# Root early, `u` late, and small steps moved between engines in the second phase of a fused two-layer kernel

**Profile.** The page is one execution under the profiler, slowest core; times in us unless marked ns, Lnnn a source line. Parts: engine busy times, 40 slices in busy tenths (PEclk is TensorE's granted clock), DMA queues, the critical chain, the costliest instruction groups (busy, mean ns, idle before and its releaser), DMA issues.

```text
span 1410.3 us, 26184 instructions
## 1 busy us (share of the span) xinstructions
PE 1216.0 (86%) x8688; PEld 504.3 (36%) x8688; DVE 1164.5 (83%) x2518; ACT 945.8 (67%) x1638; POOL 831.3 (59%) x1068
## 2 busy tenths in 40 slices
PE   1789999999999999999999999558989989989963
PEld 0223333333333333333333323224455545545542
DVE  2868999999999999999998996443898888899764
ACT  1268788878878788787887778445666575665630
POOL 5304636646646746656565465444678787777664
PEclk7589999999999999999999999778999999999976
DMA  1121111111101101101100100000000000000000
GB/s 54 46 82 43 34 37 43 35 36 43 40 30 44 41 28 43 43 28 40 43 31 29 36 12 2 0 0 1 1 16 9 8 8 16 8 8 16 8 8 22
DMA packets 52516, 37.87 MB, mean 27 GB/s; under 512 B 8864, under 2 KB 51744, under 8 KB 52384
## 3 DMA queue, kind: packets, MB, share of 16 engines
q1 hardware_dynamic: 52384, 36.22, 8.0%
HBM read 6.31 MB, written 4.19 MB: 7 GB/s over the span
## 4 chain that ended last, share of the span: by engine, by line
PE 41%; DVE 19%; POOL 14%; issue 13%; ACT 8%; SPq 3%; DMA 0%; POOLq 0%; ACTq 0%; DVEq 0%
PE bank L201 9%; PE bank L182 9%; DVE neg_max L487 8%; PE bank_pair L744 5%; PE bank_pair L169 4%; PE bank L228 3%; SPq L633 3%; PE bank L210 3%; ACT probs L377 2%; PE bank L235 2%; PE bank_pair L804 2%; POOL probs L1173 2%; PE bank L752 1%; DVE y_q L468 1%; POOL x_all L1167 1%
## 5 line engine op out<-in xcount | busy, mean ns | idle before, releaser
L487 DVE TENSOR_REDUCE neg_max<-bank_pair 128x2 f32<-128x1024 f32 x512 | 610.7, 1216 | 87.9 <-PE bank_pair L169 85.8
L377 ACT ACTIVATE probs<-bank 128x512 f32<-128x512 f32 x1024 | 569.3, 598 | 165.4 <-PE bank L182 163.0
L182 PE MATMUL bank<-q_stack,k_stack 50*128 50x512 bf16 x1024 | 352.2, 387 | 30.5 <-ACT probs L377 22.8
L201 PE MATMUL bank<-probs,v_pad 128*32 128x256 f32 x4096 | 331.7, 394 | 0.4 <-issue 0.2
L169 PE MATMUL bank_pair<-k_stack,q_stack 48*128 48x512 bf16 x1024 | 292.0, 395 | 34.4 <-DMA k_stack<-k_parts 18.0
L182 PEld LDWEIGHTS bank<-q_stack,k_stack 50*128 50x128 bf16 x1024 | 79.4, 93 | 274.5 <-ACT probs L377 234.1
L201 PEld LDWEIGHTS bank<-probs,v_pad 128*32 128x32 f32 x4096 | 83.0, 108 | 166.8 <-issue 160.3
L744 PE MATMUL bank_pair<-probs,w_gates 128*128 128x512 f32 x256 | 122.5, 624 | 0.8 <-ACT f_bf L334 0.8
L744 PE MATMUL bank_pair<-probs,w_grow 128*128 128x512 f32 x128 | 75.3, 719 | 32.2 <-ACT probs L909 30.1
L559 POOL TENSOR_SCALAR tiny<-mv_b 128x4 f32<-128x4 f32 x16 | 4.0, 252 | 163.7 <-DVE mv_b L52 163.7
L514 POOL TENSOR_TENSOR q_rest<-q_rest,q_parts 128x512 f32<-128x512 f32 x16 | 20.2, 1266 | 119.3 <-ACT q_rest L323 119.3
(11 more groups left out here) (246 smaller groups left out, 2287.7 us busy)
## 6 DMA issues: line engine op xcount, KB each, us to landing
q_stack<-q_parts SPq DMA_DIRECT2D x384, 32.0 KB
k_stack<-k_parts SPq DMA_DIRECT2D x384, 32.0 KB
x_all<-in_z_dram SPq DMA_DIRECT2D x16, 256.0 KB, 3.1
out_dram<-x_all SPq DMA_DIRECT2D x16, 256.0 KB, 2.3
q_stack<-max_rows SPq DMA_DIRECT2D x64, 8.0 KB
w_gates<-in_w_gates_dram SPq DMA_DIRECT2D x1, 512.0 KB, 3.7
w_in<-in_w_in_dram SPq DMA_DIRECT2D x1, 256.0 KB, 2.7
w_grow<-in_w_grow_dram SPq DMA_DIRECT2D x1, 256.0 KB, 3.9
```

The lines of the kernel that those rows point to most:

```text
L182: nc.tensor.matmul(st_ps[h][:, :], k_stack[par][rows, p, c * P:(c + 1) * P], q_stack[par][rows, p, :], start=True, stop=True).then_inc(s[" ...
L201: mm = nc.tensor.matmul(acc[32 * g:32 * g + 32, cols], v_pad[bpar][:, kc, 4 * a + g, :], probs[:, at + g, cols], start=(t == 0 and kc == 0 ...
L377: nc.scalar.activation(probs[:, 4 * (n % RING) + g, :], st_ps[g % 2][:, :], ACT.Exp, scale=SCALE)\
L487: nc.vector.tensor_reduce(neg_max[j // 4][:, c, j % 4, :], score_ps[c % 2][:, :, :], AX_X, ALU.max, negate=True).then_inc(s["max_read"], 1)
```

**Timings so far.**

| | us |
|---|---|
| median of 3 runs | 1412.35 (1409.59 to 1415.34) |
| the profiled execution | 1412.17 |
| its span | 1410.3 |
| PE (TensorE matmul) busy | 1216.0 (86%) |
| DVE (VectorE) busy | 1164.5 (83%) |
| ACT (ScalarE) busy | 945.8 (67%) |
| POOL (GpSimd) busy | 831.3 (59%) |
| mean granted TensorE clock | 0.942 of full speed |

**Computes.**

```python
xn = rmsnorm(x); z = xn @ W_in.T; gate, xc = split(z); xc = causal_conv4(xc)
forget, inp = split(xc @ W_gates.T + b_gates)
alpha = exp(-8 * softplus(forget_base) * sigmoid(forget))
beta  = sqrt(1 - alpha ** 2 + 1e-6)
xs    = beta * sigmoid(inp) * xc
h     = linear_recurrence(alpha, xs)            # h[t] = alpha[t] * h[t-1] + xs[t]
x = x + gelu(gate) * h @ W_out.T
x = x + (gelu(mgate) * mx) @ W_shrink.T         # mgate, mx = split(rmsnorm(x) @ W_grow.T)
# then: experts by argmax of the logits, gate = 1 / sum(exp(logits - max)),
# position in the expert below the capacity, y normalized over the features, residual
```

**Modification.**

- ScalarE: after the square of alpha come one minus the square (it was GpSimd's) and the root, both ahead of the tanh of the input gate; an explicit load of the table set `gelu_and_others` follows the root, and one of `exp_and_others` the last Gelu; the four activations that make `zx` (residual for the output product) move to the end of the round.
- VectorE: `u` moves from ahead of the statistics of x3 to behind them; the count of the chosen experts moves ahead of them; three small steps of the routed variance (square of the gate, times variance, plus epsilon) leave.
- GpSimd: gets those three steps, loses one minus; the product `gh` is made in two halves.
- TensorE: the output product runs over the halves of `gh` in the outer loop, so that the first half's 4 products need only the first half of `gh`.

The diff, without most of the renumbering of semaphore counts (`route_step` 8 to 5 per batch, `rs_y_step` 2 to 5, `gh_ready` 1 to 2):

```diff
@@ -778,9 +778,13 @@
             b = i - 2
-            wait(pe, s["gh_ready"], b + 1)
             wait(pe, s["xh_ready"], b)
-            natural(bank_o, gh, w["out"], s["wout_ps"])
+            for k in range(2):
+                wait(pe, s["gh_ready"], 2 * b + k + 1)
+                for c in range(C):
+                    mm = nc.tensor.matmul(bank_o[:, c * D:(c + 1) * D], gh[:, k, c * P:(c + 1) * P], w["out"][:, k, :],
+                                          start=(k == 0 and c == 0), stop=(k == 1), skip_group_check=True)
+            mm.then_inc(s["wout_ps"], 1)
         if live(i, -3):
@@ -858,6 +862,8 @@
                   scale=consts["k_half"][:, n:n + 1]).then_inc(s["alpha_ready"], 1)
+        if live(i, -1):
+            b = i - 1
             wait(act, s["alpha_ready"], 2 * (b + 1))
@@ -867,14 +873,13 @@
             b = i - 1
-
-            wait(act, s["rs_x2_step"], 5 * (b + 1))
-            wait(act, s["t_ready"], b - 1)
-            wait(act, s["xn2_ready"], b - 1)
-            for c in range(C):
-                A(zx[(par + 1) & 1][:, c * D:(c + 1) * D], x_all[:, b, c * D:(c + 1) * D], ACT.Identity,
-                  bias=rs_x2[(par + 1) & 1][:, 3, c:c + 1], scale=rs_x2[(par + 1) & 1][:, 1, c:c + 1])\
-                    .then_inc(s["z3_ready"], 1)
+            wait(act, s["sq_ready"], b + 1)
+            A(beta, beta, ACT.Copy, bias=1.0, scale=-1.0).then_inc(s["om_ready"], 1)
+        if live(i, -1):
+            b = i - 1
+            wait(act, s["om_ready"], b + 1)
+            A(beta, beta, ACT.Sqrt, bias=consts["tiny"][:, 0:1]).then_inc(s["beta_ready"], 1)
+        nc.scalar.preload_act_table_set("gelu_and_others")
         if live(i, -1):
@@ -898,10 +903,6 @@
                 .then_inc(s["conv_init"], 1)
-        if live(i, -1):
-            b = i - 1
-            wait(act, s["om_ready"], b + 1)
-            A(beta, beta, ACT.Sqrt, bias=consts["tiny"][:, 0:1]).then_inc(s["beta_ready"], 1)
         if live(i, -2):
@@ -914,8 +915,19 @@
             wait(act, s["gate_ps"], i + 1)
-            wait(act, s["gh_ready"], i - 1)
+            wait(act, s["gh_ready"], 2 * (i - 1))
             A(gate_g[par], pair0[:, :, :], ACT.Gelu).then_inc(s["gate_ready"], 1)
+        nc.scalar.preload_act_table_set("exp_and_others")
+        if live(i, -1):
+            b = i - 1
+
+            wait(act, s["rs_x2_step"], 5 * (b + 1))
+            wait(act, s["t_ready"], b - 1)
+            wait(act, s["xn2_ready"], b - 1)
+            for c in range(C):
+                A(zx[(par + 1) & 1][:, c * D:(c + 1) * D], x_all[:, b, c * D:(c + 1) * D], ACT.Identity,
+                  bias=rs_x2[(par + 1) & 1][:, 3, c:c + 1], scale=rs_x2[(par + 1) & 1][:, 1, c:c + 1])\
+                    .then_inc(s["z3_ready"], 1)
 
@@ -993,23 +1005,31 @@
             b = i - 4
-            q, at = s["route_step"], 8 * b
+            q, at = s["route_step"], 5 * b
             wait(dve, s["exps_ready"], b + 1)
...
             b = i - 4
-            q, at = s["route_step"], 8 * b
+            q, at = s["route_step"], 5 * b
             wait(dve, q, at + 4)
+            wait(dve, s["rs_y_step"], 5 * b)
             nc.vector.reciprocal(top[:, 3, :], top[:, 2, :]).then_inc(q, 1)
-        if live(i, -4):
-            b = i - 4
-            q, at = s["route_step"], 8 * b
-            wait(dve, q, at + 5)
-            TT(top[:, 4, :], top[:, 3, :], top[:, 3, :], ALU.mult).then_inc(q, 1)
         if live(i, -3):
...
             scaled(t, chunk(t), stats["t"][1], rs["t"][:, 1, :], s["tn_ready"])
+        if live(i, -4):
+            b = i - 4
+            qc, atc = s["count_step"], 2 * b
+            wait(dve, qc, atc)
+            nc.vector.tensor_reduce(counted[:, :], chosen[:, :, :].rearrange("p c e -> p e c"), AX_X, ALU.add)\
+                .then_inc(qc, 1)
+        if live(i, -3):
+            b = i - 3
+            wait(dve, s["x3_ready"], b + 1)
+            raw("x3", "x3", x_chunk(b))
+        if live(i, -3):
+            aggregate("x3", "x3", i - 3)
         if live(i, -1):
@@ -1017,31 +1037,11 @@
         if live(i, -4):
-            b = i - 4
-            q, at = s["route_step"], 8 * b
-            wait(dve, q, at + 6)
-            wait(dve, s["stat_y"], C * (b + 1))
-            TT(top[:, 5, :], top[:, 4, :], stats["y"][1][:, :, 1], ALU.mult).then_inc(q, 1)
-
-            qc, atc = s["count_step"], 2 * b
-            wait(dve, qc, atc)
-            nc.vector.tensor_reduce(counted[:, :], chosen[:, :, :].rearrange("p c e -> p e c"), AX_X, ALU.add)\
-                .then_inc(qc, 1)
-            wait(dve, q, at + 7)
-            wait(dve, s["rs_y_step"], 2 * b)
-            TS(rs["y"][:, 0, :], top[:, 5, :], EPS, None, ALU.add).then_inc(q, 1)
-        if live(i, -3):
-            b = i - 3
-            wait(dve, s["x3_ready"], b + 1)
-            raw("x3", "x3", x_chunk(b))
-        if live(i, -4):
 
...
             TT(placed[:, :, :], chosen[:, :, :], cum_ps.rearrange("p (c e) -> p c e", e=E), ALU.mult).then_inc(q, 1)
-        if live(i, -3):
-            aggregate("x3", "x3", i - 3)
         if live(i, -4):
@@ -1138,10 +1138,6 @@
             rsqrt("t", i - 3)
-        if live(i, -1):
-            b = i - 1
-            wait_apart(gp, s["sq_ready"], b + 1, past_wait)
-            TS(beta, beta, -1.0, 1.0, ALU.mult, ALU.add).then_inc(s["om_ready"], 1)
         if live(i, -3):
@@ -1150,18 +1146,26 @@
             b = i - 4
-            wait_apart(gp, s["route_step"], 8 * (b + 1), past_wait)
-            TT(rs["y"][:, 1, :], rs["y"][:, 0, :], half_neg, ALU.pow).then_inc(s["rs_y_step"], 1)
+            q, at = s["rs_y_step"], 5 * b
+            wait_apart(gp, s["route_step"], 5 * (b + 1), past_wait)
+            TT(top[:, 4, :], top[:, 3, :], top[:, 3, :], ALU.mult).then_inc(q, 1)
+            wait_apart(gp, q, at + 1, past_wait)
+            wait_apart(gp, s["stat_y"], C * (b + 1), past_wait)
+            TT(top[:, 5, :], top[:, 4, :], stats["y"][1][:, :, 1], ALU.mult).then_inc(q, 1)
+            wait_apart(gp, q, at + 2, past_wait)
+            TS(rs["y"][:, 0, :], top[:, 5, :], EPS, None, ALU.add).then_inc(q, 1)
+            wait_apart(gp, q, at + 3, past_wait)
+            TT(rs["y"][:, 1, :], rs["y"][:, 0, :], half_neg, ALU.pow).then_inc(q, 1)
             wait_apart(gp, s["x4_ready"], b, past_wait)
...
             wait_apart(gp, s["place_step"], 3 * (b + 1), past_wait)
-            wait_apart(gp, s["rs_y_step"], 2 * b + 1, past_wait)
+            wait_apart(gp, s["rs_y_step"], 5 * b + 4, past_wait)
             TT(rs["y"][:, 2, :], rs["y"][:, 1, :], top[:, 7, :], ALU.mult).then_inc(s["rs_y_step"], 1)
             wait_apart(gp, s["yc_ready"], b + 1, past_wait)
-            wait_apart(gp, s["rs_y_step"], 2 * (b + 1), past_wait)
+            wait_apart(gp, s["rs_y_step"], 5 * (b + 1), past_wait)
             TT(rows(acc_y), rows(acc_y), per_token(rs["y"][:, 2, :]), ALU.mult).then_inc(s["yn_ready"], 1)
@@ -1170,7 +1174,8 @@
             wait_apart(gp, s["wout_ps"], b, past_wait)
-            TT(gh, h, gate_g[(par + 1) & 1], ALU.mult).then_inc(s["gh_ready"], 1)
+            for n in range(2):
+                TT(gh[:, n, :], h[:, n, :], gate_g[(par + 1) & 1][:, n, :], ALU.mult).then_inc(s["gh_ready"], 1)
 
...
```

More of the change, by code:

```diff
@@ L810, in tensor @@
             b = i - 4
-            wait(pe, s["route_step"], 8 * b + 3)
+            wait(pe, s["route_step"], 5 * b + 3)
             wait(pe, s["count_step"], 2 * b)
@@ L844, in scalar @@
             wait(act, s["top_step"], 2 * (b + 1))
-            wait(act, s["route_step"], 8 * b)
+            wait(act, s["route_step"], 5 * b)
             A(exps[:, :, :], shifted[:, :, :], ACT.Exp).then_inc(s["exps_ready"], 1)
@@ L951, in vector @@
             wait(dve, q, 2 * b + 1)
-            wait(dve, s["route_step"], 8 * b)
+            wait(dve, s["route_step"], 5 * b)
             wait(dve, s["exps_ready"], b)
@@ L1084, in vector @@
             wait(dve, s["xs_ready"], b + 1)
-            wait(dve, s["gh_ready"], b)
+            wait(dve, s["gh_ready"], 2 * b)
             for n in range(2):
```

**Estimate beforehand.** The prediction took VectorE's taps-to-scans stretch, behind the GpSimd-TensorE-ScalarE chain, to set the 26.72 us round. 6 us over 15 rounds plus 2 us at fill and drain took 1412.35 to 1404 us, range 1387 to 1424 in 8 of 10 cases.

**Effect.** The kernel now needs 1.3% less time.

The kernel after took 1394.43 us (median of 4 runs, 1392.98 to 1396.09), the one before 1413.17 us in the same comparison: a ratio of 0.987, 95% interval 0.9845 to 0.9896, or 18.7 us less. The forecast was 1404 us, a gain of 8 us: right in direction, with the time inside the stated range, but less than half of the gain that was measured.

A forecast was written before the change was run, and what follows sets the result against it.

The forecast's parts named there:

- The chain that sets the round: Second phase: GpSimd's x norm, TensorE, ScalarE's write of the convolution's inputs (16.2 us into the round), then VectorE's unbroken stretch.
- One hold less: VectorE's last stretch: about 1.05 us less in some rounds, none in others; 0.4 us a round over 15 rounds, 6 us.
- the earlier Gelu: ScalarE's root leaves the place before Gelu; Gelu and TensorE's products come earlier by root and table load, little reaches the end.
- Fill and drain: Pipeline's first and last rounds: 2 us gained, added to the 6 us from the regular rounds.
- The way to slower: GpSimd's three large passes all precede VectorE's taps and weighting: 1.05 us more per round, 1428 us; slower by over 0.5%: 0.22.

**Why the prediction was right in direction and too small.**

**Main cause.** Before, ScalarE took the root of `beta` and the table load for the Gelu between the convolution's writes and the MLP's Gelu, and TensorE idled for that Gelu in every round, 2.38 us in most. That cost twice: the clock had fallen behind the wait in some rounds, and while the pipeline filled the wait itself was on the chain. With only the root and its table load put back into the kernel after, the time went from 1394.43 to 1413.93 us, all of the gain. Five unneeded matmuls in the wait then brought it down to 1402.2 us, so 11.7 of these 19.5 us are the clock's. Hardly any of the other 7.8 us is in the regular rounds (26.36 to 26.76 us, where the kernel after has 26.37); but GpSimd's fourth product, at the end of the fill, starts 7.75 us later.

But the early root is no gain by itself: ScalarE's part of the change alone gave 1411.4 us, against 1413.94. It pushes the tanh of the input gate back by 2.0 us (12.9 us into the round instead of 10.9). Only with `u` and the routed variance out of the way of the x3 statistics does VectorE's stretch not grow by as much, and only then does TensorE not get its idle time back in another place (2.37 us ahead of the output product, with four stretched rounds, in that run).

**The chain that sets the round: right.** The forecast held that a chain from GpSimd's norm of x through TensorE to the convolution's input, and VectorE's stretch behind it, sets the round, so that x3 statistics 2 us earlier would bring little. They were ready 1.7 us earlier (GpSimd took them up 14.88 us into the round instead of 16.60). The convolution's input is written 16.15 us into the round before and 16.27 after, and the regular round fell from 26.72 to 26.37 us, by 0.35 where 0.4 was forecast.

**One hold less: wrong, and the 0.35 near 0.4 is luck.** The 0.4 us were argued as one large GpSimd pass less in the way of VectorE in some rounds, since passes would move, partly into the scans (a hold: an instruction that has begun stands still while a pass of the other engine runs). They did move there, but they hold the scans too. A scan of 128x512 took 1.21 us undisturbed (median before) and up to 2.18; the pair took 3.29 us before and 4.09 after, while the weighting ahead of it fell from 2.06 to 1.21. That is three holds before (taps, weighting, scans) and three after (taps, and two in the scans). From the first tap to the end of the scans VectorE took 9.60 us before and 9.15 after. Of these 0.45 us, 0.20 had been a wait of x3's normalization for its reciprocal root, and 0.1 us is lost again, since the divided product of GpSimd is longer (2.50 instead of 2.36 us). This part is read from the two traces and was not tried by itself, so that the holds are the cause is argued, not shown.

The Trainium skill, page "SBUF — State Buffer", section "Who interferes with whom", says that a VectorE instruction with two SBUF inputs contends with a GpSimd instruction that reads SBUF. The trace agrees, for the scan (1.21 against 2.18 us).

**The step that failed: the earlier Gelu was priced at nothing.** The forecast said that the Gelu and TensorE's products behind it come earlier, and that little of this reaches the end, as the chain through GpSimd and TensorE is untouched. So the sum had no term for the clock, that is for the three stretched rounds of before (28.60, 28.53 and 28.72 us among those of 26.72), 5.3 us of the difference. They come from the 2.38 us in which TensorE waited for the Gelu: behind this wait the product ran in some rounds at a granted clock of 0.55 and took 3.50 us instead of 1.98. The output product of the next round then started 1.8 us later into it, and the round grew by 1.8 to 2.0 us. With five unneeded matmuls in that idle time and nothing else changed, the kernel before took 1406.58 us instead of 1413.94, and no regular round was stretched. In the kernel after with its root put back, the same matmuls brought 1413.93 down to 1402.2 us. The wait had been seen, but the forecast was read from the rows of one regular round, in which it is off the chain.

The Trainium skill, page "TensorE: Matmul & The Clock Gate", section "HAM oscillation — how this bites in real kernels", says that idle gaps between groups of matmuls drop the clock, so that the next group starts cold. The trace agrees with 0.55 after 2.38 us of idle time, though only in some rounds, and the waits in the page's example are longer than this one.

**Fill and drain: mis-sized.** They were put at 2 us. In the profiled executions the two fill rounds gained 3.06 and 2.51 us and the last round 2.09, and the drain gave back 3.10, so 4.6 us in all. In the fill, TensorE's wait for the Gelu was on the chain (2.81 us ahead of the second MLP product before, none after). The first fill round, 27.01 us before and 23.95 after, took 24.19 us with ScalarE's part alone; the second, 28.88 and 26.37, still took 27.51 and so needs the rest of the change. In the drain TensorE ran at a granted clock of 0.64 through the last expert and shrink products (1358 to 1370 us), where before it had 0.78; the shrink product took 3.75 us instead of 2.02. That fits with the other kernels: over the ten profiled executions of this case, the three with a granted clock of 0.56 in the drain (this kernel, the one without the division, and ScalarE's part with late `u`) took 57.8 to 58.8 us for it, the seven with 0.62 to 0.73 took 51.4 to 55.1. What sets this clock was not tried. Another 2.65 us lie ahead of the second product, mostly in the first phase, whose code is the same.

**The way to slower.** It was given as three large GpSimd passes in front of VectorE's taps, 1.05 us a round. The three holds are there, but were there before. What could have made it slower was another wait: `u` left ahead of the x3 statistics, and all else changed, costs 0.68 us a round (1402.73 us), and the routed variance left on VectorE, with the placing step ahead of the statistics' second half, 1.07 us (1404.96 us). Which of those two things carries the 1.07 stays open: a variance step on 128x4 elements took 1.26 us beside GpSimd's addition instead of 0.17 us, and the placing step waited 1.52 us for TensorE. The division of the product was worth nothing measurable (1396.59 us without it). With the variance left on VectorE the kernels with and without the division took 1404.96 and 1409.09 us, but this is no case for it: in the profiled executions GpSimd's last product starts at 1351.83 and 1351.68 us, and the difference lies in the drain behind it, where TensorE's granted clock was 0.69 and 0.56.

**What to carry to other kernels.**

Look at several rounds, not one: a round that is sometimes 2 us longer points to a cost which the regular round doesn't show, and an idle time of TensorE that sits on no chain can still be dear through the clock of the work behind it. A few unneeded matmuls in that idle time are a quick test of how dear. And an edit that takes a wait from one engine can hand it to another: here the early root took TensorE's wait for the Gelu away and gave VectorE one for the tanh. Taking out any one of three edits (early root, late `u`, moved variance) cost 8 to 20 us, while ScalarE's part alone, or everything but the early root, gave nothing that could be measured.

**What the runs showed that I had not expected.**

- The scan on VectorE is held by GpSimd's large passes: 1.21 us undisturbed, up to 2.18 us beside them.
- A VectorE step on 128x4 elements took 1.26 us beside GpSimd's addition, 0.17 us otherwise, so that moving tiny steps to another engine was part of 10 us. It goes the other way too: with `u` behind the x3 statistics, GpSimd's first step on them takes 1.11 us beside `u`, where it took 0.23 us before; nothing waited for it in the regular rounds of the kernel after.
- After the same idle time of 2.38 us the clock fell in some rounds and not in others (products of 3.50 and 1.98 us). What decides between them stays open.
- The drain, whose work hardly differs between the kernels, took 51.4 to 58.8 us, longest where TensorE's granted clock in it was 0.56. Differences of a few us between two runs can come from there.
- ScalarE ran the input gate's tanh right behind the load for the Gelu with no further load: the load ended at 1166.63 and the tanh began at 1166.64, so the early load cost 1.28 us and no more.
